# A decoder layer on one core: the expert sum is turned by VectorE and sixteen transfers instead of TensorE, and the output stages move to later chunks

### What does this kernel compute?

```python
g = jnp.einsum('bsh,ehf->ebsf', x, w_gate)
u = jnp.einsum('bsh,ehf->ebsf', x, w_up)
h = jax.nn.silu(g) * u
expert_out = jnp.einsum('ebsf,efh->ebsh', h, w_down)
...
out = jnp.einsum('ebsh,bse->bsh', expert_out, cw)
...
x = _layernorm(x + _L0_attn_ref(x, ...), axis=-1)
x = _layernorm(x + _L0_xattn_ref(x, ctx_768, ...), axis=-1)
x = _layernorm(x + _L0_ffn_ref(x, ...), axis=-1)
```

### What was edited?

For the groups 0 to 14, VectorE turns each 32 x 32 block of `ysum` in place of TensorE (chunk 4, into the new tile `yt`), and sixteen transfers, issued by the sync engine in chunk 9, put the blocks where they belong in `yo`. The residual sum and statistics move from chunk 5 to 20, GpSimd's part from 6 to 21, the normalisation from 7 to 25, the store from 19 to 26 (in the last stage from 12 to 27). The load of the next group's input moves from chunk 8 to 20. The last group keeps TensorE's transposes. Some small tiles now share memory.

```diff
-    "SP": {("xl",): (8, 0), ... ("st",): (19, 2), ...
+    "SP": {("xl",): (20, 0), ... ("st",): (26, 1), ...
...
+    Y_DMAS = (P // BLK) ** 2
+        yt = sb("yt", [P, T, P])
...
+            def move_y(f):
+
+                sp.wait_ge(y_turned, f + 1)
+                sp.wait_ge(out_stored, 16 * (f + 1))
+                for i in range(P // BLK):
+                    for j in range(P // BLK):
+                        rows_, cut = slice(BLK * j, BLK * (j + 1)), slice(BLK * i, BLK * (i + 1))
+                        sp.dma_start(yo[cut, :, rows_], yt[rows_, :, cut]).then_inc(y_moved, 16)
...
+                    if n == 9 and f > 0:
+                        move_y(f - 1)
...
-                    if n == 12 and last:
+                    if n == 27 and last:
                         store(f - 1)
...  TensorE
                             pe.wait_ge(s_ready, 3 * g + 1)
-                            if g > 1:
-                                pe.wait_ge(r3_ready, g - 1)
...
             def transpose_y(f):
                 pe.wait_ge(sum_done, (E - 1) * (f + 1))
-                if f > 0:
-                    pe.wait_ge(r3_ready, f)
...
-                        if n == 4 and before is not None:
-                            transpose_y(before)
...  ScalarE
-                    if n == 7 and before is not None:
+                    if n == 25 and before is not None:
                         finish_y(before)
...  VectorE
                 if e == 0 and f > 0:
-                    dve.wait_ge(yt_done, f)
+                    dve.wait_ge(y_turned, f)
...
+            def turn_y(f):
+
+                dve.wait_ge(sum_done, (E - 1) * (f + 1))
+                if f > 0:
+                    dve.wait_ge(y_moved, 16 * Y_DMAS * f)
+                ve.transpose(yt[:, :, :].rearrange("p b t -> p (b t)"),
+                             ysum[:, :, :].rearrange("p b t -> p (b t)")).then_inc(y_turned, 1)
...
-                dve.wait_ge(yt_done, f + 1)
-                dve.wait_ge(out_stored, 16 * (f + 1))
-                link(ve.tensor_tensor(yo[:, :, :], turn_ps.rearrange("p (b d) -> p b d", b=T),
+                if f < G - 1:
+                    dve.wait_ge(y_moved, 16 * Y_DMAS * (f + 1))
+                    y = yo[:, :, :]
+                else:
+                    dve.wait_ge(yt_done, 1)
+                    dve.wait_ge(out_stored, 16 * (f + 1))
+                    y = turn_ps.rearrange("p (b d) -> p b d", b=T)
+                link(ve.tensor_tensor(yo[:, :, :], y,
                                       x2[f % 2][:, :, :], ALU.add), ffn_link, fb)
...
-                    if n == 5 and before is not None:
+                    if n == 4 and before is not None:
+                        turn_y(before)
+                    if n == 20 and before is not None:
                         add_y(before)
...  GpSimd
-                    if n == 6 and before is not None:
+                    if n == 21 and before is not None:
                         raise_variance(before)
```

More of the change, by code:

```diff
@@ L240, in build_decoder @@
         vareps3, rstd3, shift3 = (sb(n, [P, T]) for n in ("vareps3", "rstd3", "shift3"))
-        xmax, xsum, xrec = sb("xmax", [P, T]), sb("xsum", [P, T]), sb("xrec", [P, T])
+        xmax, xrec = sb("xmax", [P, T]), sb("xrec", [P, T])
+        xsum = xmax
         lg = sb("lg", [P, 2 * T, E])
-        lmax, lsum, lrec = (sb(n, [P, 2 * T]) for n in ("lmax", "lsum", "lrec"))
+        lmax, lrec = (sb(n, [P, 2 * T]) for n in ("lmax", "lrec"))
+        lsum = lmax
         cw = sb("cw", [P, E, T])
@@ L246, in build_decoder @@
         cwb = sb("cwb", [P, NCW, T, P])
-        csum, crec = sb("csum", [P, T]), sb("crec", [P, T])
+        csum, crec = xmax, xrec
         v_loc = nc.dram_tensor("v_loc", [NLOC, T, PADT // DIL, P], F32, kind="Internal").ap()
@@ L259, in build_decoder @@
         xb_loaded, pad_zero, rt_done = sem("xb_loaded"), sem("pad_zero"), sem("rt_done")
+        y_turned, y_moved = sem("y_turned"), sem("y_moved")
         dve_setup, pe_bias, bias_ready, act_setup = sem("dve_setup"), sem("pe_bias"), sem("bias_ready"), sem("act_setup")
```

### What did one profiled run look like?

The page is one execution under the profiler, slowest core; times in us unless marked ns, Lnnn a source line. Parts: engine busy times, 40 slices in busy tenths (PEclk is TensorE's granted clock), DMA queues, the critical chain, the costliest instruction groups (busy, mean ns, idle before and its releaser), DMA issues.

```text
span 1560.9 us, 42148 instructions
## 1 busy us (share of the span) xinstructions
PE 1488.4 (95%) x16774; PEld 1182.9 (76%) x16774; DVE 881.4 (56%) x1786; ACT 967.3 (62%) x1700; POOL 1130.1 (72%) x956
## 2 busy tenths in 40 slices
PE   3579999999999999999999999999999999999996
PEld 3457787777778787787878788777777787777775
DVE  4155665746556474665747466574656657465543
ACT  2345757656575666667666666765667576566753
POOL 5556876868678686867868687686868768686776
PEclk7579999999999999999999999999999999999998
DMA  4311121302212121121212112131221312121110
GB/s 123 108 45 42 41 60 28 65 29 50 44 36 58 41 57 30 52 49 35 58 39 52 38 42 59 29 64 36 46 48 40 61 27 64 30 50 35 28 41 21
DMA packets 190966, 74.13 MB, mean 47 GB/s; under 512 B 136498, under 2 KB 172340, under 8 KB 190772
## 3 DMA queue, kind: packets, MB, share of 16 engines
q1 hardware_dynamic: 189536, 71.01, 19.4%
q10 hardware_dynamic: 1236, 0.44, 0.1%
HBM read 59.55 MB, written 11.83 MB: 46 GB/s over the span
## 4 chain that ended last, share of the span: by engine, by line
PE 90%; ACT 3%; issue 2%; POOL 2%; DVE 1%; ACTq 0%; DMA 0%; POOLq 0%; DVEq 0%
PE ring L609 15%; PE ring L611 14%; PE ring L610 14%; PE y_ps L609 8%; PE y_ps L610 7%; PE y_ps L611 7%; PE pair L543 7%; PE pair L463 6%; PE pair L472 2%; ACT big L682 1%; PE pair L573 1%; PE pair L579 1%; PE pair L591 1%; PE pair L561 1%; PE pair L480 1%
## 5 line engine op out<-in xcount | busy, mean ns | idle before, releaser
L1110 POOL TENSOR_TENSOR hL<-sh,hH 128x512 fp32r<-128x512 f32 x512 | 659.0, 1292 | 276.0 <-ACT hH L782 273.1
L795 ACT ACTIVATE sh<-ring 128x512 f32<-128x512 f32 x512 | 306.1, 598 | 435.7 <-PE ring L611 434.9
L1008 DVE TENSOR_TENSOR sh<-sh,ring 128x512 f32<-128x512 f32 x512 | 348.8, 681 | 316.3 <-PE ring L611 213.4
L609 PE MATMUL ring<-x2H,wH 128*128 128x512 f32 x1024 | 425.2, 415 | 3.7 <-DVE x2L L958 3.7
L610 PE MATMUL ring<-x2L,wH 128*128 128x512 f32 x1024 | 400.3, 391 | 0.0
L611 PE MATMUL ring<-x2H,wL 128*128 128x512 f32 x1024 | 400.2, 391 | 0.0
L782 ACT CAST hH<-sh 128x512 fp32r<-128x512 f32 x512 | 313.7, 613 | 2.4 <-DVE sh L1008 1.0
L609 PEld LDWEIGHTS ring<-x2H,wH 128*128 128x128 f32 x1024 | 192.8, 188 | 47.5 <-issue 7.6
L611 PEld LDWEIGHTS ring<-x2H,wL 128*128 128x128 f32 x1024 | 192.5, 188 | 42.4
L610 PEld LDWEIGHTS ring<-x2L,wH 128*128 128x128 f32 x1024 | 193.2, 189 | 36.6 <-issue 3.6
L609 PE MATMUL y_ps<-hH,wH 128*128 128x512 f32 x512 | 214.8, 419 | 3.3 <-POOL hL L1110 2.1
(11 more groups left out here) (126 smaller groups left out, 1602.5 us busy)
## 6 DMA issues: line engine op xcount, KB each, us to landing
cwb<-cwd SPq DMA_DIRECT2D x128, 256.0 KB, 3.4
x_cut<-in_x SPq DMA_DIRECT2D x64, 64.0 KB, 2.8
xb<-in_x SPq DMA_DIRECT2D x16, 256.0 KB, 2.8
v_loc<-vS SPq DMA_DIRECT2D x64, 64.0 KB, 1.8
Vst<-v_loc SPq DMA_DIRECT2D x128, 32.0 KB, 1.9
out<-yo SPq DMA_DIRECT2D x16, 256.0 KB, 3.9
v_atr<-vS SPq DMA_DIRECT2D x48, 64.0 KB, 2.0
Vst<-v_loc SPq DMA_DIRECT2D x192, 8.0 KB, 1.8
```

Source lines behind the costliest of these rows:

```text
L609: nc_pe.matmul(dst, wH[(slice(None), *w)][:, a:a + P], rh, start=start, stop=False)
L795: sc.activation(sh[:, n % 4, :], ring[2 * (NCH * f + n) % 3][:, :], ACT.Silu).then_inc(silu_ready, 1)
L1008: ve.tensor_tensor(sh[:, n % 4, :], sh[:, n % 4, :], ring[(2 * (NCH * f + n) + 1) % 3][:, :], ALU.mult)\
L1110: po.tensor_tensor(hL[:, n % 4, :], sh[:, n % 4, :], hH[:, n % 4, :].bitcast(F32), ALU.subtract)\
```

### How long did it take before?

| | before |
|---|---|
| median of 3 runs | 1563.64 us (1563.4 to 1564.88) |
| the profiled execution | 1562.7 us, its span 1560.9 us |
| granted TensorE clock, mean | 0.973 |
| TensorE matmul busy | 1488.4 us, 95% |
| VectorE busy | 881.4 us, 56% |
| ScalarE busy | 967.3 us, 62% |
| GpSimd busy | 1130.1 us, 72% |
| mean DMA rate | 47 GB/s |
| chain that ended last | TensorE 90% of the span |

### Faster or slower?

Change in run time: -0.38%.

The median of 8 runs is 1559.05 us (1557.92 to 1560.43), against 1565.04 us for 8 runs of the kernel before, the three timed first among them; the ratio is 0.9962 with a 95% interval of 0.9951 to 0.9973, so 4.2 to 7.7 us were gained. The profiled execution after took 1558.82 us with a span of 1556.9 us, 4.0 us less than the span before.

A forecast was written before the change was run, and what follows sets the result against it. TensorE was taken to bound the stages changed: 1563.6 - 5.2 (transposes removed) + 9.8 (stall) = 1568.2 us. As some delay may be absorbed, the likeliest time was put at 1567.5 us, range 1558 to 1573.

The forecast's parts named there:

- TensorE bounds these stages: Where the change acts, TensorE's matmuls follow each other without idle time and the other engines wait for it.
- The removal at 0.35 us a stage: Four transposes fewer on TensorE in each of 15 stages, 0.35 us a stage, take 5.2 us off the path.
- The stall behind the normalisation: Output normalisation in chunk 25 delays x for TensorE's chunk 27 transposes: 0.7 us in 14 stages, 9.8 us.
- Nothing counted for VectorE's stages and the transfers: VectorE's turn, add and statistics and the sixteen transfers find room on VectorE and the queue, so nothing is counted.
- The strongest way to the other side: The stall does not grow and only the removal counts, 1558.4 us; faster by over 0.2% was given 0.25.

### Why was the prediction wrong?

It forecast 4.6 us slower by its sum (the likeliest time 1567.5 us), from two terms: 5.2 us for the transposes taken from TensorE, and 9.8 us for a stall behind ScalarE's output normalisation in its new place, chunk 25. The kernel became 6.0 us faster by the medians, from 1565.04 to 1559.05 us.

The main cause of the gain is that TensorE, which bounds the kernel, no longer does the transposes: with these alone left out, the kernel before fell from 1564.39 to 1558.5 us, 0.9963 (0.9947 to 0.9978). What the later output stages cost (a stall of 7.0 us by the traces) and what they bring (about 3.4 us by the traces, from VectorE's work, and 2.5 us, measured with the store alone moved) came out near balance, and the prediction counted only the cost.

**TensorE bounds these stages: right.** A stage (the 32 chunks of one group of sequences) takes 92.12 us before and 92.14 after, in the median; only chunks 4 and 5 and chunk 27 of an ordinary stage changed at all.

**The removal at 0.35 us a stage: right in kind, too small.** Chunks 4 and 5 together fell from 4.70 to 4.23 us, and their separate changes are 0.35 and 0.11 us. The prediction stopped at the first matmul behind the transposes; that one was itself slow, with 0.32 us to the next (845.82 to 846.14) where 0.23 is the pitch, most of the 0.11 us. That makes 0.46 us a stage and 15 x 0.46 = 6.9 us, instead of 5.2.

**The stall behind the normalisation: right in mechanism, mis-sized.** It was predicted at 0.7 us in 14 stages and measured at 0.50 (chunk 27: 2.74 to 3.24 us), so 7.0 us and not 9.8. With the normalisation in chunk 23, where ScalarE has room, chunk 27 was back at 2.74 us and the kernel took 1552.14 us, 6.9 us less than with the change as it was made (5.6 us, if each is set against the kernel before timed beside it). The prediction set the listed 1.65 us against the listed idle time of 0.93 us. But listed durations overlap: the four activations begin at 814.68, and the next one at 816.24, before 814.68 + 1.65 = 816.33. They hold ScalarE for 1.56 us, and a cast lets the next instruction begin 0.51 us after its own start (814.17 to 814.68), so the room before the change was 815.59 - (814.05 + 0.51) = 1.03 us, from the cast at 814.05 to the SiLU at 815.59. That leaves 0.53. The Trainium skill, page "Perfetto Trace Analysis", section "DVE / Act Engine Instruction", says that the end listed for such an instruction is when its writes are acknowledged, later than the time at which the next one may begin; the trace agrees, by 0.09 us here.

**Nothing counted for VectorE's stages and the transfers: a step that failed.** The prediction held that the sum and the statistics, once moved, neither cost nor bring anything. In their old place they did cost. In the last stage they delayed VectorE's product, and through the cast TensorE, by 1.4 us in chunk 7 (3.44 to 2.04 us after the change). In all five other kernels that were traced with this work in chunk 5 that chunk took 3.43 to 3.58 us, also with the transposes left out, or with the normalisation and the store moved late. Part of the delay is the last small step of the statistics, which took 1.03 us there, until a running GpSimd operation ended, and 0.17 us where none was running. The transposes of the last stage also stood behind GpSimd's last sum: chunk 4 fell there by 0.98 us, 0.63 more than elsewhere. In ordinary stages the move keeps the gain whole: with the transposes left out while VectorE's work stayed in chunk 5, TensorE lost 0.14 us in chunk 10 of 14 stages, 2.0 us, which the change does not lose. Moving VectorE's work alone was not tried. For the sixteen transfers and VectorE's turn, to count nothing was right as far as the trace shows: no engine is listed as waiting for them.

**The store was not counted either.** Moved alone from chunk 19 to 26 (in the last stage from 12 to 27) it brought the kernel before from 1564.39 to 1561.91 us, 0.9986 (0.9977 to 0.9996). Before, its queue issued it ahead of chunk 16, where TensorE runs many tiny matmuls; a pause of 1.05 us there became 0.37. Why TensorE pauses for a transfer on which it does not wait is not shown: the profile names no releaser.

**What turned the sign.** With the two counted terms at their measured sizes the sum is -6.9 + 7.0, about nothing. What was counted as nothing makes the rest: 1.4 and 0.6 us in the last stage by the traces, 2.5 us for the store by its run, together an estimate of 4.4 us faster, where 6.0 were measured with an interval of 4.2 to 7.7.

The same from the runs: the transposes left out -5.9 us; normalisation and store late together +4.0 (1563.77 to 1567.76 us); the input loads late alone +1.3 (1565.11 us, ratio 1.0008, not distinguishable from none). With 3.4 us from the traces for VectorE's moved work (1.4 and 2.0) this is -5.3 or, with the loads, -4.0. About 1 to 2 us stay within what these runs can't tell.

**The strongest way to the other side named 1558.4 us, near the measured 1559.05, but for a reason that did not hold:** it needed the stall not to grow, and it grew by 0.50 us a stage. That the time came out there is luck: terms that were not counted made up for the stall.

### What carries over to other kernels?

An operation that moves to another place has two effects to price: the room it finds there, and the room it leaves behind; look at who waited for that engine in the old place, in the stages with the least other work above all, and at whether its small operations end only when another engine's do. Room on an engine is read from start to start, not from listed durations and idle times. Where the engine that bounds the kernel runs dense streams of tiny instructions, try large transfers outside that stretch; here a 256 KB store moved away brought 2.5 us, for a reason that is not shown.

### What did the runs show that was not expected?

- Four transposes of 128 x 128 fp32 cost TensorE 0.46 us between wide matmuls, of which 0.11 us lies in the matmuls behind them.
- The same VectorE addition of 128 x 512 took 0.68 us with inputs from PSUM and SBUF, though in 15 of its 16 cases a GpSimd operation was running as it started. With both inputs in SBUF it took 1.45 us in chunk 5 and 0.80 us in chunk 20: it ended 0.55 us after the GpSimd operation that was running as it started, in all 30 cases of two traces, and that one had 0.90 us to go in chunk 5 and 0.25 us in chunk 20 (1.12 and 0.33 us in the last stage, with 1.67 and 0.88 us for the addition).
- A VectorE operation on 128 x 4 numbers took 0.17 us, but where a GpSimd operation was running as it started, 1.42 or 1.43 us (in 14 stages of the kernel before), 1.03 us (in its last) and 0.96 us (in the last stage of the kernel after); each time it ended 0.02 to 0.03 us after the GpSimd operation.
- In dense runs of tiny matmuls TensorE pauses at few and fixed places: chunk 16 of two or three of the stages 3, 8 and 13 in the four traced kernels with all transposes, of stages 3 and 6 in the four that leave out those of 15 groups (in one also 9 and 12), by 0.3 to 3.4 us a stage. This was seen in the traces only; which instructions stand where is a likely cause, and it was not tested.
- Sixteen transfers of 16 KB in pieces of 128 bytes landed in 2.0 us each (median), and no engine is listed as waiting for any of the 240.
